# Eight rounds of 128 rows in one TensorE loop, with an unpacked head per round

## The chip, the cores and the metric

The kernel runs on one core of a Trainium2 chip. The metric is the device time of one execution in microseconds, the median of the runs shown. Five engines work side by side: TensorE (PE; its weight loads are PEld in the profile), VectorE (DVE), ScalarE (ACT), GpSimd (POOL) and SyncE (SP), which here issues the large transfers.

## What is computed

The first layers of a chess evaluation net, over 1024 positions. Two sparse feature matrices of 1024 x 5128 are multiplied by one weight matrix of 5128 x 128; a bias, a mix by side to move and a small head follow.

```python
w = w_in @ W_ft + b_ft
b = b_in @ W_ft + b_ft
l0 = us * jnp.concatenate([w, b], axis=1) + them * jnp.concatenate([b, w], axis=1)
l0 = jnp.clip(l0, 0.0, 1.0)
l1 = jnp.clip(l0 @ W1 + b1, 0.0, 1.0)      # 256 -> 32
l2 = jnp.clip(l1 @ W2 + b2, 0.0, 1.0)      # 32 -> 32
return l2 @ Wo + bo                        # 32 -> 1
```

All of it is float32. The two feature matrices are 42 MB, W_ft is 2.6 MB.

## The kernel before

**Tiling.** The 5128 features are 40 tiles of 128 (on the partitions) and a remainder of 8. The rows are taken in four groups of 256; a group's columns are 256 rows of w_in and 256 of b_in, 512 in all. The first three groups are multiplied as 512-column matmuls into one bank of `ft` each, the last as two halves of 256 columns.

**The stream.** `x_ring` holds the 40 tiles of one group (10.5 MB). SyncE (L188 to L202) issues the transfers in parts of 4 to 8 tiles and, for the last group, in pieces down to half a tile (`CUTS`); from the second group on each waits in `tiles_free` until the tiles it overwrites are converted by VectorE and summed by ScalarE.

**Exact products.** W_ft is split once by VectorE into a high and a low part (`split_weights`, L369 to L379: mask, copy, subtract, each over 4 tiles, ten times, between the converts of the first group). Every x tile is converted to the fp32r type into `x_unit`, a ring of 5 buffers of 1024 columns (`convert`, L385), and multiplied by both parts (L282 and L283). `converted` counts the units for TensorE and SyncE, `unit_used` gives buffers back. ScalarE sums the low halves of all x elements (L257); only if a sum isn't zero, a second path at the end redoes the work in float32. With the inputs here it isn't taken.

**Mix and head.** When a group's sums are complete, VectorE makes four operations beside the next group (`mix`, L400, L402, L405 and L409: product with us, product with them, sum, clip). The head follows on TensorE at three places of the next group: `add_bias` (L293) and `layer` (L303, L307, L310), with VectorE's clips and copy (L414, L418, L422) between. The head is packed: 64 columns for 256 rows, in four blocks of 32 outputs over the 128 partitions, so layer 0 is eight matmuls into four column blocks, and layers 1 and 2 have block-diagonal weights that GpSimd builds at the start. These matmuls are float32, which the profile shows as two records each.

**The sums' start.** The remainder features and the bias go in by one float32 matmul per bank (`begin_sums`, L290), all five ahead of the first data.

**Order.** Each engine has its own program and they meet in semaphores. TensorE and VectorE run group 0 as straight code, groups 1 and 2 in a loop, and group 3 as straight code with its own unit list (`HALF_UNITS`). After the last matmul VectorE mixes the last half, the head follows, and SyncE stores 1024 results (L205).

Of the kernel before, what the change touches and what calls it, by code (L numbers as in the profile page):

```python
# [12 lines left out]
F32 = mybir.dt.float32  # L14
# [9 lines left out]
P = 128  # L24
# [11 lines left out]
T = 8  # L36
SLOTS = TILES // T
UT = 2
UNIT = UT * GC
UNITS = TILES // UT  # L40
BUFFERS = 5
HIGH_BITS = 0xFFFFF000
WT = 4


MIXES = FULL + 2

CUTS = (0, 8, 16, 24, 32, 40, 48, 56, 62, 67, 71, 74, 76, 78, 79, 80)  # L50
PIECES = list(zip(CUTS, CUTS[1:]))


def half_units():

    out = []
    for k, (a, b) in enumerate(PIECES):
        n = -(-(b - a) // (2 * UT))
        step = -(-(b - a) // n)
        out += [(s, min(s + step, b), k) for s in range(a, b, step)]  # L60
    return out


HALF_UNITS = half_units()
FIRST_HALF = sum(b <= TILES for _, b, _ in HALF_UNITS)


HEAD_AT = (4, 6, 8)
CLIP_AFTER = (6, 8, 11)
MIX_AFTER = (1, 3)  # L70
HALF_MIX_AFTER = (13, 15)


Q = P // L2
# [5 lines left out]
SMALL = WR_AT + L1  # L80

FIRST_CUTS = (0, 4, 8, 16, 24, 32, 40)
FIRST = list(zip(FIRST_CUTS, FIRST_CUTS[1:]))

PART_CUTS = (0, 8, 16, 24, 32, 36, 40)
PARTS = list(zip(PART_CUTS, PART_CUTS[1:]))


WHOLE_PARTS = PARTS[:-2] + [(PART_CUTS[-3], PART_CUTS[-1])]
CHECKS = len(FIRST) + (FULL - 1) * len(PARTS) + len(PIECES)  # L90
W_CUTS = (0, 8, 40)
W_FIRST = list(zip(W_CUTS, W_CUTS[1:]))


def build(nc, x_main, x_last, x_rem, w_main, small, biases, sides, out):
    with ExitStack() as ctx:
# [436 lines left out]
```

## Time and profile before

| | us |
|---|---|
| median of 3 runs | 119.18 (119.10 to 119.31) |
| the profiled execution | 119.13 |
| its span on the core | 117.40 |
| PE busy | 93.7 |
| PEld busy | 71.9 |
| DVE busy | 77.1 |
| ACT busy | 78.2 |

The span runs from the first to the last record on the core; about 1.7 us of the execution lie around it. Busy times overlap between the engines. The DMA queues moved 44.85 MB, at a mean of 382 GB/s over the span. A PE record shows when a matmul starts; its end is modelled and overlaps the next record, so distances between starts are the price of a matmul in a stream.

### The profile page before, as it was taken

Reading aid. Unit: us, or ns where it says so; the run is one execution under the profiler, and the core shown is the slowest. Engines: PE = TensorE matmul, PEld = TensorE weight load, DVE = VectorE, ACT = ScalarE, POOL = GpSimd, SP = SyncE. Lnnn points to the kernel's source line nnn. Section 1 sums busy time; section 2 is a strip of 40 time slices with the busy share of each in tenths; the row PEclk is TensorE's granted clock in tenths of the full one; section 3 lists DMA queues with packets and bytes.
Section 4 is the critical chain, followed back from the end, with each engine's and each line's share of the span. In section 5 each row is a group of like instructions: output and inputs, shape, how many; then the busy total and the mean of one; then the engine's idle time right before and its main releaser. Section 6 shows DMA issues by size and latency. Waiting matters only on the chain.

```text
span 117.4 us, 1570 instructions
## 1 busy us (share of the span) xinstructions
PE 93.7 (80%) x516; PEld 71.9 (61%) x516; DVE 77.1 (66%) x152; ACT 78.2 (67%) x67; POOL 4.7 (4%) x15
## 2 busy tenths in 40 slices
PE   0004995798888894999989697999999999999951
PEld 0003653575555583767558475676689899899940
DVE  1355062999999996563835698366658955497561
ACT  0433060959669592966959669696998888699900
POOL 1330700000000000000000000000000000000000
PEclk9999999689999999999999999999999999999999
DMA  3999999999999999999999999999999999999100
GB/s 66 420 399 419 416 438 413 436 436 419 436 419 436 436 419 422 419 430 430 436 430 419 424 436 436 430 394 427 422 419 424 413 419 422 414 407 358 43 0 10
DMA packets 5123, 44.85 MB, mean 382 GB/s; under 512 B 598, under 2 KB 987, under 8 KB 1915
## 3 DMA queue, kind: packets, MB, share of 16 engines
q1 hardware_dynamic: 4904, 44.57, 90.9%
q10 hardware_dynamic: 212, 0.19, 0.8%
q8 instruction: 4, 0.07, 0.2%
q14 instruction: 3, 0.02, 0.1%
HBM read 44.75 MB, written 0.00 MB: 381 GB/s over the span
## 4 chain that ended last, share of the span: by engine, by line
DMA 50%; PE 24%; DVE 16%; issue 5%; SPq 2%; ACT 0%; DVEq 0%; ACTq 0%
DMA x_ring<-x_main 50%; PE ft L282 11%; PE ft L283 10%; DVE x_unit L385 8%; DVE w_low L379 3%; DVE w_cut L375 1%; DVE w_high L378 1%; PE bc L293 1%; SPq L192 1%; DVE mixed L405 1%; PE bc L303 1%; SPq L191 1%; PE bc L307 1%; PE bc L310 1%; DVE by_them L402 1%
## 5 line engine op out<-in xcount | busy, mean ns | idle before, releaser
L257 ACT ACTIVATE low_copy<-x_ring 128x2048 uint8<-128x2048 uint16 (+7 forms) x33 | 74.9, 2269 | 29.1 <-DMA x_ring<-x_main 26.3
L282 PE MATMUL ft<-x_unit,w_high 128*128 128x512 f32 (+1 forms) x200 | 71.6, 374 | 9.4 <-DVE x_unit L385 9.1
L283 PE MATMUL ft<-x_unit,w_low 128*128 128x512 f32 (+1 forms) x200 | 68.3, 358 | 0.0
L385 DVE CAST x_unit<-x_ring 128x1024 fp32r<-128x1024 f32 (+3 forms) x84 | 51.7, 663 | 24.2 <-DMA x_ring<-x_main 17.7
L282 PEld LDWEIGHTS ft<-x_unit,w_high 128*128 128x128 f32 x200 | 39.1, 196 | 22.3 <-DVE x_unit L385 6.7
L283 PEld LDWEIGHTS ft<-x_unit,w_low 128*128 128x128 f32 x200 | 39.3, 197 | 4.5
L290 PE MATMUL ft<-xr_sb,small_sb 9*128 9x512 f32 (+1 forms) x10 | 2.1, 947 | 10.5 <-DMA xr_sb<-x_rem 10.5
L290 PEld LDWEIGHTS ft<-xr_sb,small_sb 9*128 9x128 f32 x10 | 1.2, 313 | 10.6 <-issue 10.4
L379 DVE TENSOR_TENSOR w_low<-w_sb,w_cut 128x512 fp32r<-128x512 f32 x10 | 6.8, 684 | 0.0
L375 DVE TENSOR_SCALAR w_cut<-w_sb 128x512 uint32<-128x512 uint32 x10 | 4.2, 421 | 3.5 <-DMA w_sb<-w_main 3.5
L257 ACT ACTIVATION_READ_ACCUMULATOR low_copy<-x_ring 128x1 f32 (+1 forms) x33 | 6.2, 187 | 0.0
L378 DVE CAST w_high<-w_cut 128x512 fp32r<-128x512 f32 x10 | 4.3, 428 | 0.3
L293 PEld LDWEIGHTS bc<-ones_row,bias_sb 1*128 1x128 f32 (+1 forms) x24 | 2.6, 148 | 2.7 <-issue 2.1
L293 PE MATMUL bc<-ones_row,bias_sb 1*128 1x64 f32 (+1 forms) x24 | 4.2, 265 | 0.0
L257 ACT ACT_TABLE_LOAD x1 | 1.3, 1283 | 4.1 <-issue 4.1
L400 DVE TENSOR_TENSOR by_us<-ft,ut 128x512 f32 (+2 forms) x5 | 2.9, 579 | 1.2 <-PE ft L283 1.2
L405 DVE TENSOR_TENSOR mixed<-by_us,by_them 128x512 f32<-128x512 f32 (+1 forms) x5 | 2.9, 583 | 0.1
L402 DVE TENSOR_TENSOR by_them<-ft,ut 128x512 f32 (+2 forms) x5 | 2.9, 574 | 0.0
L414 DVE TENSOR_SCALAR l<-bc 128x64 f32<-128x64 f32 x4 | 0.9, 223 | 2.9 <-PE bc L303 2.9
L418 DVE TENSOR_SCALAR l<-bc 128x64 f32<-128x64 f32 x4 | 0.9, 224 | 2.7 <-PE bc L307 2.7
L243 POOL PARTITION_BROADCAST ut<-sides_sb x1 | 2.3, 2294 | 5.1 <-DMA sides_sb<-sides 5.1
L303 PE MATMUL bc<-l,small_sb 128*32 128x64 f32 x64 | 1.8, 225 | 0.9 <-DVE l L409 0.9
(23 smaller groups left out, 12.5 us busy)
## 6 DMA issues: line engine op xcount, KB each, us to landing
x_ring<-x_main SPq DMA_DIRECT2D x13, 2048.0 KB, 21.2
x_ring<-x_last SPq DMA_DIRECT2D x7, 1024.0 KB, 18.5
x_ring<-x_main SPq DMA_DIRECT2D x4, 1024.0 KB, 16.7
w_sb<-w_main SPq DMA_DIRECT2D x1, 2048.0 KB, 11.6
x_ring<-x_last SPq DMA_DIRECT2D x1, 768.0 KB, 19.9
x_ring<-x_last SPq DMA_DIRECT2D x1, 640.0 KB, 20.0
w_sb<-w_main SPq DMA_DIRECT2D x1, 512.0 KB, 4.2
x_ring<-x_last SPq DMA_DIRECT2D x1, 512.0 KB, 20.9
```

Of the source, the lines that this page charges most:

```text
L257: nc.scalar.activation(low_copy[:, buf, 0:b - a], low, ACT.Copy, accum_out=place).then_inc(checked, 1)
L282: nc.tensor.matmul(bank, w_high[:, w0 + t], x[:, t], start=False, stop=False)
L283: mm = nc.tensor.matmul(bank, w_low[:, w0 + t], x[:, t], start=False, stop=stop and t == tiles - 1)
L290: nc.tensor.matmul(bank, small_sb[rows, WR_AT:WR_AT + L1], xr_sb[rows, a:b], start=True, stop=False)
L293: nc.tensor.matmul(head_sums(i), head_bias[i], ones_row[:, :], start=True, stop=False)
L303: mm = nc.tensor.matmul(sums[L2 * q:L2 * q + L2], w1[side], x, start=False, stop=side == 1)
L375: nc.vector.tensor_scalar(w_cut[:, i % 2].bitcast(U32), w.bitcast(U32), HIGH_BITS, None, ALU.bitwise_and).then_inc(w_masked, 1)
L378: nc.vector.tensor_copy(high, w_cut[:, i % 2]).then_inc(w_split, 1)
L379: nc.vector.tensor_tensor(low, w, w_cut[:, i % 2], ALU.subtract).then_inc(w_split, 1)
L385: nc.vector.tensor_copy(x_unit[:, buf, 0:b - a], x_ring[:, a:b]).then_inc(converted, 1)
L402: nc.vector.tensor_tensor(them, rows(bank), side(1), ALU.mult).then_inc(mix_step, 1)
L405: nc.vector.tensor_tensor(rows(mixed[:, 0:2 * n]), us, them[:, :, ::-1], ALU.add).then_inc(mix_step, 1)
```

## The change

The rows are taken in eight rounds of 128, with 256 columns each (`RR`, `RC`). TensorE runs all eight in one nested loop over `half` and `bank`: the starting matmul, 13 steps of 1 to 4 tiles, and the head of the round before at steps 3, 5 and 7 (in round 0 on buffers that GpSimd has set to 1). VectorE's unit is 4 tiles of 256 columns, the same 1024 elements as before; in round 0 it splits weights before each of the ten units. It runs rounds 0 and 1 and the last two as straight code and the four between in a loop of two pairs. `x_ring` now holds two rounds, the same bytes as a group before, and the parts and pieces of the transfers are cut in 256-column tiles.

The head isn't packed: 128 columns and 32 outputs in every layer. Layer 0 has a bias matmul and two matmuls; the biases of layers 1 and 2 are one more weight row against a row of ones, so each is one matmul. The mix has one product operation over 512 elements (both sides), a sum and a clip over 256. The remainder lies in one set of 128 partitions, set to 1 beforehand (2048 columns, 512 before), and its matmul uses all of them. The four transfers of the remainder are one, us and them come in as 16 parts of 512 B, and the transfer of the biases and GpSimd's block copies are gone. The output is one row of 1024.

The core of the diff:

```diff
-GR = 256
-GC = 2 * GR
-GROUPS = ROWS // GR
-FULL = GROUPS - 1
-HR = GR // 2
-HC = GC // 2
+RR = 128
+RC = 2 * RR
+ROUNDS = ROWS // RR
+LAST = ROUNDS - 1
+PAIRS = ROUNDS // 2
+HALF = ROUNDS // 2
...
+UT = 4
+BUFFERS = 5
...
+STEP_CUTS = (0, 4, 8, 12, 16, 20, 24, 28, 32, 34, 36, 38, 39, 40)
+STEPS = list(zip(STEP_CUTS, STEP_CUTS[1:]))
+N = len(STEPS)
+
+
+HEAD_AT = (3, 5, 7)
+MIX_AFTER = (1, 2)
+CLIP_AFTER = (5, 7, 8)
...
+FIRST_CUTS = (0, 8, 16, 32, 48, 64, 80)
+FIRST = list(zip(FIRST_CUTS, FIRST_CUTS[1:]))
+PART_CUTS = (0, 16, 32, 48, 56, 64, 72, 76, 80)
+PARTS = list(zip(PART_CUTS, PART_CUTS[1:]))
+CUTS = (0, 8, 16, 24, 32, 40, 48, 56, 64, 68, 72, 74, 76, 78, 79, 80)
+PIECES = list(zip(CUTS, CUTS[1:]))
...
+    return sum(a < tile for a, _ in STEPS) + sum(TILES + a < tile for a, _ in STEPS)
...
+            def bring(g, a, b, landed):
+                sp.dma_start(x_ring[:, RC * a:RC * b], x_main[g, :, RC * a:RC * b]).then_inc(landed, 16)
...
-            for g in range(GROUPS):
-                act.dma_start(xr_sb[32 * g:32 * g + REM, :], x_rem[:, GC * g:GC * g + GC]).then_inc(rem_landed, 16)
-            act.dma_start(sides_sb[:, :], sides).then_inc(sides_landed, 16)
-            act.dma_start(bias_sb[:, :], biases).then_inc(biases_landed, 16)
+            act.dma_start(xr_sb[0:REM, :], x_rem).then_inc(rem_landed, 16)
+            act.dma_start(row_sb[:, :].rearrange("o (k n) -> o k n", k=SPREAD), row[:, :, 0:ROW]).then_inc(row_landed, 16)
...
-                    for q in range(Q):
-                        for side in range(2):
-                            x = l0[:, side].rearrange("p (h q r) -> p h q r", q=Q, r=HR // Q)[:, :, q]
-                            mm = nc.tensor.matmul(sums[L2 * q:L2 * q + L2], w1[side], x, start=False, stop=side == 1)
-                    mm.then_inc(h1_done, 1)
...
+                    nc.tensor.matmul(sums, small_sb[0:1, B1_AT:B1_AT + L2], ones_row[:, :], start=True, stop=False)
+                    pe.wait_ge(l0_ready, s + 1)
+                    nc.tensor.matmul(sums, small_sb[:, W1_AT[0]:W1_AT[0] + L2], l0[:, 0], start=False, stop=False)
+                    nc.tensor.matmul(sums, small_sb[:, W1_AT[1]:W1_AT[1] + L2], l0[:, 1], start=False,
+                                     stop=True).then_inc(h1_done, 1)
...
-                    nc.tensor.matmul(sums, w2_sb[:, :], l1[:, :], start=False, stop=True).then_inc(h2_done, 1)
+                    nc.tensor.matmul(sums, small_sb[:, W2_AT:W2_AT + L3], l1[:, :], start=True,
+                                     stop=True).then_inc(h2_done, 1)
                 if i == 2:
                     pe.wait_ge(l2_ready, s + 1)
-                    nc.tensor.matmul(sums, wo_sb[:, :], l2[:, :], start=False, stop=True).then_inc(hy_done, 1)
+                    nc.tensor.matmul(sums, small_sb[:, WO_AT:WO_AT + 1], l2[:, :], start=True,
+                                     stop=True).then_inc(hy_done, 1)
...
-            for g in range(FULL):
-                begin_sums(ft[:, g], g)
-            for h in range(2):
-                begin_sums(half_bank(h), FULL, HC * h, HC * h + HC)
-            for u in range(UNITS):
-                if u % (WT // UT) == 0:
-                    pe.wait_ge(w_split, 2 * (u // (WT // UT)) + 2)
-                multiply(ft[:, 0], u, u % BUFFERS, UT * u, UT, GC, u == UNITS - 1)
+            pe.wait_ge(rem_landed, 16)
             pe.wait_ge(ones_set, 3)
-            pe.wait_ge(biases_landed, 16)
-            pe.wait_ge(blocks_set, 2 * Q)
-            with pe.Fori(1, FULL) as r:
-                for u in range(UNITS):
-                    multiply(ft[:, r], UNITS * r + u, u % BUFFERS, UT * u, UT, GC, u == UNITS - 1)
-                    if u in (5, 9, 13):
-                        add_bias((u - 5) // 4)
-                        layer((u - 5) // 4, r - 1, r)
-
-            for j, (a, b, _) in enumerate(HALF_UNITS):
-                h = a // TILES
-                multiply(half_bank(h), UNITS * FULL + j, j % BUFFERS, a - h * TILES, b - a, HC, b % TILES == 0)
-                if j in HEAD_AT:
-                    add_bias(HEAD_AT.index(j))
-                    layer(HEAD_AT.index(j), FULL - 1, FULL)
-            pe.wait_ge(y_ready, FULL)
-            for i in range(3):
-                add_bias(i)
-            layer(0, FULL, MIXES)
+            with pe.Fori(0, 2) as half, pe.Fori(0, HALF) as bank:
+                sums = ft[:, bass.ds(bank * (2 * RC) + half * RC, RC)]
+                begin_sums(sums, bank * RC + half * (HALF * RC))
+                for j, (a, b) in enumerate(STEPS):
+                    if a % UT == 0:
+                        pe.wait_ge(w_split, 2 * (a // UT) + 2)
+                    pe.wait_ge(converted, bank * N + half * (HALF * N) + j + 1)
+                    for t in range(a, b):
+                        x = x_unit[:, t // UT % BUFFERS, RC * (t % UT):RC * (t % UT) + RC]
+                        nc.tensor.matmul(sums, w_high[:, t], x, start=False, stop=False)
+                        mm = nc.tensor.matmul(sums, w_low[:, t], x, start=False, stop=t == TILES - 1)
+                    mm.then_inc(unit_used, 1)
+                    if j in HEAD_AT:
+                        layer(HEAD_AT.index(j), bank + half * HALF)
...
+            def buffer_free(u, r):
+
+                if u >= BUFFERS:
+                    dve.wait_ge(unit_used, N * r + sum(a < UT * (u - BUFFERS + 1) for a, _ in STEPS))
+                else:
+                    dve.wait_ge(unit_used, N * (r - 1) + sum(a < UT * (u + BUFFERS + 1) for a, _ in STEPS))
+
+            def convert(half, a, b):
+
+                to = x_unit[:, a // UT % BUFFERS, RC * (a % UT):RC * (a % UT) + RC * (b - a)]
+                at = TILES * half
+                nc.vector.tensor_copy(to, x_ring[:, RC * (at + a):RC * (at + b)]).then_inc(
+                    converted, sum(a <= c < b for c in STEP_CUTS))
...
+                    sums = ft[:, bass.ds(at, RC)].rearrange("p (k s r) -> p k s r", k=1, s=2)
+                    of = ut[:, :, bass.ds(row, RR)].rearrange("p k (s r) -> p k s r", s=1)
+                    nc.vector.tensor_tensor(by_side[:, :, :].rearrange("p k (s r) -> p k s r", s=2),
+                                            sums.to_broadcast([P, 2, 2, RR]), of.to_broadcast([P, 2, 2, RR]),
+                                            ALU.mult).then_inc(mix_step, 1)
                 if i == 1:
-                    nc.vector.tensor_tensor(them, rows(bank), side(1), ALU.mult).then_inc(mix_step, 1)
+                    dve.wait_ge(mix_step, 2 * m + 1)
+                    them = by_side[:, 1].rearrange("p (s r) -> p s r", s=2)
+                    nc.vector.tensor_tensor(mixed[:, :].rearrange("p (s r) -> p s r", s=2),
+                                            by_side[:, 0].rearrange("p (s r) -> p s r", s=2), them[:, ::-1],
+                                            ALU.add).then_inc(mix_step, 1)
                 if i == 2:
-                    dve.wait_ge(mix_step, 3 * m + 2)
-                    nc.vector.tensor_tensor(rows(mixed[:, 0:2 * n]), us, them[:, :, ::-1], ALU.add).then_inc(mix_step, 1)
...
+            def round_before(u, r, at):
+
+                if u == MIX_AFTER[0]:
+                    dve.wait_ge(unit_used, N * r)
+                    mix(0, r - 1, at, (r - 1) * RR)
+                if u == MIX_AFTER[1]:
+                    mix(1, r - 1)
+                    mix(2, r - 1)
+                if u == CLIP_AFTER[0]:
+                    clip_l1(r)
+                if u == CLIP_AFTER[1]:
+                    clip_l2(r)
+                if u == CLIP_AFTER[2]:
+                    copy_y(r, (r - 1) * RR)
+
+            for half in range(2):
                 for u in range(UNITS):
-                    if UT * u in PART_CUTS:
-                        dve.wait_ge(x_landed[PART_CUTS.index(UT * u)], 16 * r)
-                    convert(UNITS * r + u, u % BUFFERS, UNIT * u, UNIT * (u + 1))
-                    if u == 3:
-                        dve.wait_ge(unit_used, UNITS * r)
-                        for i in range(4):
-                            mix(i, r - 1, ft[:, r - 1], (r - 1) * GR, GR)
-                    if u == 7:
-                        clip_l1(r - 1)
-                    if u == 11:
-                        clip_l2(r - 1)
-                    if u == 15:
-                        copy_y(r - 1, r - 1)
-
...
+                    if half == 0:
+                        split_weights(u)
+                    if TILES * half + UT * u in FIRST_CUTS:
+                        dve.wait_ge(first_landed[FIRST_CUTS.index(TILES * half + UT * u)], 16)
+                    if half == 1 or u >= BUFFERS:
+                        buffer_free(u, half)
+                    convert(half, UT * u, UT * u + UT)
+                    if half == 1:
+                        if u == 0:
+                            dve.wait_ge(ut_spread, 1)
+                        round_before(u, 1, place(0))
...
```

## Rows read from the trace of the kernel before

**Rows 1.** The page: busy times, and the DMA row of its 40 slices.

```profile
PE 93.7 (80%) x516; PEld 71.9 (61%) x516; DVE 77.1 (66%) x152; ACT 78.2 (67%) x67; POOL 4.7 (4%) x15
...
DMA  3999999999999999999999999999999999999100
```

**Rows 2.** Timeline (start us, us, engine, line): ScalarE and VectorE at two landings.

```profile
35.22 3.62 ACT L257 ACTIVATE low_copy<-x_ring 128x4096 uint8<-128x4096 uint16 x1 [1.18 <-DMA x_ring<-x_main]
...
109.20 1.52 DVE L385 CAST x_unit<-x_ring 128x512 fp32r<-128x512 f32 x4 [0.26 <-DMA x_ring<-x_last]
```

**Rows 3.** The chain that ended last (start us, us, what), its end.

```profile
111.58 0.42 DVE by_us L400
...
113.72 0.24 DVE l L414
...
115.07 0.21 DVE y_sb L422
```

**Rows 4.** Timeline of PE from 94 us: head steps, 256-column stream, last matmul.

```profile
94.50 0.28 PE L283 MATMUL ft<-x_unit,w_low 128*128 128x256 f32 x1
94.71 0.43 PE L293 MATMUL bc<-ones_row,bias_sb 1*128 1x64 f32 x2
95.07 0.45 PE L303 MATMUL bc<-l,small_sb 128*32 128x64 f32 x16
95.45 0.38 PE L282 MATMUL ft<-x_unit,w_high 128*128 128x256 f32 x1
95.67 0.28 PE L283 MATMUL ft<-x_unit,w_low 128*128 128x256 f32 x1
...
100.03 0.28 PE L283 MATMUL ft<-x_unit,w_low 128*128 128x256 f32 x1
100.24 0.27 PE L293 MATMUL bc<-ones_row,bias_sb 1*4 1x64 f32 x2
100.44 0.28 PE L310 MATMUL bc<-l,wo_sb 128*4 128x64 f32 x2
...
100.87 0.28 PE L283 MATMUL ft<-x_unit,w_low 128*128 128x256 f32 x1
...
108.06 0.28 PE L283 MATMUL ft<-x_unit,w_low 128*128 128x256 f32 x1
...
111.26 0.28 PE L283 MATMUL ft<-x_unit,w_low 128*128 128x256 f32 x1
```

**Rows 5.** Timeline of PE, 512-column matmuls up to the end of the loop.

```profile
83.92 0.39 PE L283 MATMUL ft<-x_unit,w_low 128*128 128x512 f32 x1
...
88.93 0.39 PE L283 MATMUL ft<-x_unit,w_low 128*128 128x512 f32 x1
89.16 0.28 PE L282 MATMUL ft<-x_unit,w_high 128*128 128x256 f32 x1
```

**Rows 6.** Groups by form (busy us, mean ns): the float32 matmuls.

```profile
L290 PE MATMUL ft<-xr_sb,small_sb 9*128 9x512 f32 x6 | 2.1, 1132 | 10.5 <-DMA xr_sb<-x_rem 10.5
L290 PE MATMUL ft<-xr_sb,small_sb 9*128 9x256 f32 x4 | 2.1, 670 | 0.0
...
L310 PE MATMUL bc<-l,wo_sb 128*4 128x64 f32 x8 | 1.1, 219 | 0.3 <-DVE l L418 0.3
```

**Rows 7.** Timeline of VectorE in the first group: converts and splits.

```profile
20.53 1.29 DVE L385 CAST x_unit<-x_ring 128x1024 fp32r<-128x1024 f32 x2 [2.20 <-DMA x_ring<-x_main]
...
26.95 0.42 DVE L375 TENSOR_SCALAR w_cut<-w_sb 128x512 uint32<-128x512 uint32 x1
...
28.35 1.29 DVE L385 CAST x_unit<-x_ring 128x1024 fp32r<-128x1024 f32 x2
29.56 0.42 DVE L375 TENSOR_SCALAR w_cut<-w_sb 128x512 uint32<-128x512 uint32 x1
```

**Rows 8.** Groups by form: a product over 512 elements.

```profile
L400 DVE TENSOR_TENSOR by_us<-ft,ut 128x512 f32 x2 | 1.4, 682 | 0.0
```

**Rows 9.** By stretch, busy: PE, PEld, DVE, ACT, POOL; granted clock, DMA share, GB/s.

```profile
20.00:24.00 4.00, 2.63 (x6) 2.16 (x7) 3.43 (x7) 3.47 (x1) 0.00 (x0) 0.65 1.00 426
```

More of the change, by code:

```diff
@@ L27 @@
 L1, L2, L3 = 128, 32, 32
-GR = 256
-GC = 2 * GR
-GROUPS = ROWS // GR
-FULL = GROUPS - 1
-HR = GR // 2
-HC = GC // 2
+RR = 128
[4 more added lines that the diff above has]
+HALF = ROUNDS // 2
 TILES = FEATS // P
 REM = FEATS - TILES * P
[L36 to L39, printed above, removed]
+PLACES = 2 * TILES
+HIGH_BITS = 0xFFFFF000
+UT = 4
+BUFFERS = 5
 UNITS = TILES // UT
[L41 to L74, printed above, removed]
+STEP_CUTS = (0, 4, 8, 12, 16, 20, 24, 28, 32, 34, 36, 38, 39, 40)
[4 more added lines that the diff above has]
+CLIP_AFTER = (5, 7, 8)
 W1_AT = (0, L2)
@@ L79, with steps_to, build @@
 WR_AT = WO_AT + 1
[L80 to L90, printed above, removed]
+B1_AT = WR_AT + L1
+SMALL = B1_AT + L2
 W_CUTS = (0, 8, 40)
 W_FIRST = list(zip(W_CUTS, W_CUTS[1:]))
-def build(nc, x_main, x_last, x_rem, w_main, small, biases, sides, out):
+FIRST_CUTS = (0, 8, 16, 32, 48, 64, 80)
[4 more added lines that the diff above has]
+PIECES = list(zip(CUTS, CUTS[1:]))
+WHOLE_CUTS = (0, 16, 32, 48, 64, 80)
+WHOLE_PARTS = list(zip(WHOLE_CUTS, WHOLE_CUTS[1:]))
+BESIDES = [c for c, (a, _) in enumerate(PARTS) if a not in WHOLE_CUTS]
+CHECKS = len(FIRST) + (PAIRS - 2) * len(PARTS) + len(PIECES)
+SPREAD = 16
+ROW = 2 * ROWS // SPREAD
+ROW_PITCH = ROW + 16
+def steps_to(tile):
+    return sum(a < tile for a, _ in STEPS) + sum(TILES + a < tile for a, _ in STEPS)
+def build(nc, x_main, x_rem, w_main, small, row, out):
     with ExitStack() as ctx:
@@ L273, in _ @@
                 act.wait_ge(checked, i - 1)
[L274 removed]
+                sum_low(k % 2, a, b, low_sums[:, i:i + 1])
         @block.tensor
         def _(pe):
[L278 to L285 removed]
@@ new lines, in _ @@
+            with dve.Fori(1, PAIRS - 1) as g:
+                for half in range(2):
+                    for u in range(UNITS):
+                        if TILES * half + UT * u in PART_CUTS:
+                            dve.wait_ge(x_landed[PART_CUTS.index(TILES * half + UT * u)], 16 * g)
+                        buffer_free(u, 2 * g + half)
+                        convert(half, UT * u, UT * u + UT)
+                        at, then = place(1 + half), place(3 + half)
+                        round_before(u, 2 * g + half, (then - at) * g + 2 * at - then)
@@ new lines, in _ @@
+            for half in range(2):
+                for u in range(UNITS):
+                    buffer_free(u, ROUNDS - 2 + half)
+                    for k, (a, b) in enumerate(PIECES):
+                        begin, end = max(a - TILES * half, UT * u), min(b - TILES * half, UT * u + UT)
+                        if begin < end:
+                            dve.wait_ge(piece_landed[k], 16)
+                            convert(half, begin, end)
+                    round_before(u, ROUNDS - 2 + half, place(ROUNDS - 3 + half))
```

313 lines of the change are left out of this document (115 added, 198 removed).

## The prediction

> **What bounds the kernel now.** I read the page first. The DMA row of the slices stands at nine tenths or more almost to the end, so the x stream is the first suspect, and TensorE is busy in 80% of the span [rows 1]. The landings confirm the stream: the last part of the first group is there at 35.22 us and the last piece of the last group at 109.20 [rows 2], so 73.98 us for three groups, 24.7 us for 512 columns over 40 feature tiles, or 12.3 us for what the change calls a round. The chain of waits then shows where this stops being the whole story: the end hangs on TensorE's last matmul, after which mix, clip, head and output follow [rows 3], and the PE timeline shows 256-column matmuls without a hole from 100.87 to 108.06 [rows 4]. So the stream sets the pace for most of the span, but TensorE is close behind it and is the engine that ends last. What matters is how much TensorE time a round of 128 rows needs against 12.3 us, and when TensorE gets out of the first round.
>
> The reader is to see three prices. A 512-column matmul follows the one before after (88.93 - 83.92) / 22 = 0.228 us [rows 5]. A 256-column one follows after (108.06 - 100.87) / 60 = 0.120 us [rows 4]. And an inserted head step costs the main stream the distance of the second main matmul behind it from the last one ahead of it, less two normal distances (0.24): layer 0 costs 95.67 - 94.50 - 0.24 = 0.93 us, layer 2 costs 100.87 - 100.03 - 0.24 = 0.60 us [rows 4].
>
> **The change part by part.**
>
> *Matmuls.* Before: 240 of 512 columns and 160 of 256, 240 x 0.228 + 160 x 0.120 = 73.9 us. After: 640 of 256 columns, 76.7 us, so 9.58 us a round (80 x 0.120). That is 2.8 us more, none of it hidden if TensorE is the bound. The Trainium skill ("TensorE: Matmul & The Clock Gate", Back-to-back issue gap) puts a warm matmul at N/2.4 + 2.5 ns, which would be 109 ns here and 8.7 us a round. The 60 distances of 0.120 us speak against it; the measured price is used, and what the rule would give is a rival below.
>
> *fp32 matmuls.* Each is two records. The pair of L310 lasts 0.28 us, one record 0.219 [rows 4, 6]: the second begins 0.06 us after the first, the price of streaming 64 columns. So 128 columns are 0.11 us and 256 are 0.22 us a record. The first-group rows bound this from above: 512 columns against 256 are 1132 - 670 = 462 ns a record at the half clock that TensorE still had there, 0.23 us at full clock [rows 6].
>
> *Head per round.* The old layer 0 has 16 records on four column groups, which overlap: from 95.07 to the next main matmul are only 0.38 us [rows 4], that is about 0.23 for 15 starts and 0.15 for the end and the change of operands. Not packed, there are 4 records of 128 columns behind one another: 3 x 0.11 + 0.11 + 0.10 = 0.54, 0.16 more. The bias pair takes 0.36 before [rows 4] and 0.11 + 0.11 + 0.12 = 0.34 after. Layer 0 is then 0.93 + 0.16 - 0.02 = 1.07 us. Layers 1 and 2 lose their bias pair (100.44 - 100.24 = 0.20) and stream 128 columns for 64: 0.60 - 0.20 + 0.11 = 0.51 us each. Sum 2.09 us a round; per 256 rows that is 4.2 us where before about 2.3 stood (layer 1 between the other two). The Trainium skill (the same page, Part 3) says that matmuls on different column groups run concurrently; the 16 records in 0.45 us agree [rows 4], so giving the packing up has a price.
>
> *The starting matmul.* It was ahead of all data and is now in the loop, on 128 rows and 256 columns: two records of 0.22 us. Of layer 2's 0.60 us, 0.40 are the frame of one pair with 64 columns; two records longer by 0.165 each give 0.73 us a round.
>
> *Round price.* 9.58 + 2.09 + 0.73 = 12.40 us. From below: 9.58 and the bare streams (10 head records x 0.11, 2 x 0.22) give 11.1. From above: the loop now jumps back eight times. No row shows a jump under a TensorE that is never idle; the nearest are the rows of L282 over the exit of the old loop, 88.93 to 89.16, an ordinary distance [rows 5], and at worst I allow 0.5 us, the size of one more head pair. Nearest to the case is the exit row, so I take nothing for it. The waits on converted units: copy_y waits for layer 2, and behind it on VectorE stands the convert of the round's last unit. hy_done comes about 0.6 us behind the last matmul of step 7 (0.21 to the pair, 0.11, and the 0.3 from there to the copy), the copy takes about 0.2 (0.21 with 64 columns [rows 3]), the convert 0.69, so the unit is there at 1.5; TensorE wants it at 1.5 to 1.6 (0.51 for layer 2, 8 x 0.12 for step 8). That is a tie; I take 0.05 us. T = 12.45 us a round, against 12.3 of the stream.
>
> *The first round.* It is paced by VectorE, as before, but all ten weight splits now fall to its 80 matmuls. Before, one split and two converts take 29.56 - 26.95 = 2.61 us, the two converts 29.56 - 28.35 = 1.21, so a split is 1.40 and a split with one convert 2.00 us [rows 7]. The third landing is at 20.53 [rows 7] and in bytes the landings are cut as before; tiles 16 to 19 are converted then (0.61), and five times 2.00 follow: 31.1 us. TensorE's last step is 8 x 0.12 and a start of 0.2 behind: **32.3 us**. The second round's data have landed by 35.22 [rows 2], three us later, and VectorE needs only 0.61 a unit for them, so from 32.3 on TensorE has work without end.
>
> *VectorE otherwise.* The product op writes 512 elements: 0.68 us by the row of the same size [rows 8]; the sum and the clip have half its elements, I estimate below 0.5 each, and the three small ops have 128 columns where 0.24 stands for 64 [rows 3], about 0.3 each. That is 2.5 us and with ten converts of 0.61 us 8.6 of 12.4. The mix stands behind the wait for the end of the round before, with two units converted ahead and 0.73 + 16 x 0.12 = 2.6 us of TensorE work against 0.3 + 0.6 + 0.61: hidden. If that cover went, each round would lose about 1 us. ScalarE sums the same elements in parts of the same size or somewhat smaller: two more starts a pair, hidden under the stream.
>
> *Queues.* A part is issued when its old tiles are converted and summed. VectorE runs about 10 us behind the landings now (44.8 against 35.2 for the end of round 1), of the 24.7 us that the ring holds; the stream keeps going. The larger memset ahead of ScalarE's DMAs delays the rest rows and the sides by about 1.5 us; both are needed only with the first converts or after 31 us. The sides in 16 parts and the smaller GpSimd work are off the path: nothing.
>
> *The tail.* Layer 0 has 4 records of 0.11 for 16 starts of 0.015 (+0.2), each of the three small ops has 128 columns (+0.06 each over the 0.21 to 0.24 of before), layer 2 streams longer (+0.05 to 0.1), the one product op is as long as the two: **+0.4 us** on the 6.1 us from the last matmul's start (111.26) to the end of the span [rows 3, 4].
>
> *Sum.* 32.3 + 7 x 12.45 = 119.45 for TensorE's end; less 0.12, plus 6.1 and 0.4: span 125.8. Around the span lie 119.13 - 117.40 = 1.73 us; the profiled run is within 0.05 of the median of 119.18. **Predicted: 127.6 us.**
>
> **The rivals.**
>
> *The stream still ends last (faster).* If a round cost TensorE no more than (110.2 - 32.3) / 7 = 11.1 us, each piece would be multiplied as it lands. The last landing (about 109.7) with a convert of 0.29, a start and two matmuls ends at 110.3, where TensorE ended at 111.4 before: -1.1 + 0.4, **118.5 us**. For it: the bare streams alone come to just 11.1. Against it: the changes between operand kinds are in every head row of the trace.
>
> *Cheaper changes (slower, less).* With the head and the start at about 2.1 us a round in place of 2.8, T = 11.7: **122.4 us**.
>
> *Matmuls at the rule's distance.* Every distance at 0.109 in place of 0.120 takes 0.9 us off a round: **121.4 us**. This is the rule of the Trainium skill's page named above. The rows speak against it.
>
> *TensorE's clock.* In the stretch from 20 to 24 us the granted clock is 0.65 [rows 9], behind 2.20 us in which VectorE, and TensorE with it, waited for the third landing [rows 7]. In the new first round TensorE works 0.96 of each 2.0 us. If it falls to 1.2 GHz near the end of it, the last step costs 1.0 us more and the next microseconds run at half rate, 1 to 2 us more: **129.5 us**.
>
> *The loop issues late.* If a jump or a wait on a register uncovers 0.5 to 1 us a round, T = 13.2: **132.9 us**.
>
> *It does not do what it says.* If the loop ran its eight rounds but VectorE's mix blocked TensorE, it would give the same 1 us a round; it is counted in the last one.
>
> **How the numbers follow.** Forecast 0.56 (125.0 to 128.8 by T from 12.1 to 12.6), clock 0.17, cheaper changes 0.12, late issue 0.07, the rule's distance 0.02, stream last 0.06. The range from 124.0 to 131.5 takes in the forecast, the clock and the near side of the rest, and leaves out about 0.2. About 0.2% is what a measurement of this kernel can tell from no change. Faster is the case of the stream (0.06), and between it and the next there is 0.03 for no change.
>
> **What would show it.** In the new profile: the first 256-column step of round 1 at about 33 us; then PE without holes, each round 12.3 to 12.6 us from one starting matmul to the next; 0.12 us between main matmuls; layer 0 at 1.07 and the others at 0.51; x landed by 110 while TensorE goes on to about 119; idle of ScalarE and VectorE at the end released by PE. Wrong would be a round of 11.1 us or less, holes put down to DMA after 60 us, or a PE that leaves the first round well before 32 us.

## The result, and the profile after

| | before | after |
|---|---|---|
| median, us | 119.22 (4 runs, 119.1 to 119.31) | 127.44 (4 runs, 127.2 to 127.94) |
| ratio, 95% interval | | 1.0693 [1.0671, 1.0715] |
| profiled execution; span | 119.13; 117.4 | 127.20; 125.4 |
| start of TensorE's last main matmul | 111.26 | 119.05 |
| from there to the end of the span | 6.1 | 6.35 |

The change costs 8.2 us; 127.6 was predicted. The page of the changed kernel, busy times and DMA row, against [rows 1]:

```profile
PE 107.8 (86%) x748; PEld 93.6 (75%) x748; DVE 84.1 (67%) x169; ACT 79.0 (63%) x75; POOL 3.1 (3%) x8
...
DMA  4999999999999999999999999999999999800000
```

The stream is done five slices before the end, where it reached almost to it before. TensorE is busy 14 us longer and alone sets the end. By stretch (busy us of PE, PEld, DVE, ACT, POOL; granted clock, DMA share, GB/s), 40 us from the middle:

```profile
60.00:100.00 40.00, 39.77 (x298) 34.95 (x297) 26.17 (x51) 33.07 (x32) 0.00 (x0) 1.00 1.01 422
```

The timeline of PE: the end of the first round, one head, the last unit of a round with the next starting matmul (L247), the boundary in the middle of the kernel, and the last main matmul, against [rows 4]:

```profile
32.58 0.28 PE L280 MATMUL ft<-x_unit,w_low 128*128 128x256 f32 x1
32.82 0.69 PE L247 MATMUL ft<-xr_sb,small_sb 128*128 x2
...
33.47 0.28 PE L280 MATMUL ft<-x_unit,w_low 128*128 128x256 f32 x1
...
37.05 0.28 PE L280 MATMUL ft<-x_unit,w_low 128*128 128x256 f32 x1
37.26 0.40 PE L253 MATMUL hd<-ones_row,small_sb 1*32 1x128 f32 x2
37.59 0.41 PE L255 MATMUL hd<-l,small_sb 128*32 128x128 f32 x2
...
38.37 0.28 PE L280 MATMUL ft<-x_unit,w_low 128*128 128x256 f32 x1
...
41.05 0.28 PE L280 MATMUL ft<-x_unit,w_low 128*128 128x256 f32 x1
...
42.48 0.28 PE L280 MATMUL ft<-x_unit,w_low 128*128 128x256 f32 x1
42.69 0.38 PE L264 MATMUL hd<-l,small_sb 128*1 128x128 f32 x2
...
43.23 0.28 PE L280 MATMUL ft<-x_unit,w_low 128*128 128x256 f32 x1
...
43.94 0.28 PE L280 MATMUL ft<-x_unit,w_low 128*128 128x256 f32 x1
44.05 0.38 PE L279 MATMUL ft<-x_unit,w_high 128*128 128x256 f32 x1
44.27 0.28 PE L280 MATMUL ft<-x_unit,w_low 128*128 128x256 f32 x1
...
69.63 0.28 PE L280 MATMUL ft<-x_unit,w_low 128*128 128x256 f32 x1
70.14 0.69 PE L247 MATMUL ft<-xr_sb,small_sb 128*128 x2 [0.23 <-issue]
...
70.78 0.28 PE L280 MATMUL ft<-x_unit,w_low 128*128 128x256 f32 x1
...
119.05 0.28 PE L280 MATMUL ft<-x_unit,w_low 128*128 128x256 f32 x1
```

Seven rounds take 119.05 - 32.58 = 86.47 us, 12.35 each; first main matmul to first main matmul they are 12.26, 12.29, 12.77, 12.29, 12.34 and 12.20 us. Only the third, over the boundary at 70 us, stands out. A main matmul costs (42.48 - 41.05) / 12 = 0.119. Layer 0 costs 38.37 - 37.05 - 0.24 = 1.08, layer 2 43.23 - 42.48 - 0.24 = 0.51, layer 1 (40.04 to 40.81) 0.53.

Two things in these rows were hardly in the sum. From 44.05 to 44.27 TensorE restarts after a late unit, 0.10 us longer than a plain distance; in rounds 2 to 5 (round 0 is the first) two distances are longer there, as in 56.20, 56.40, 56.62, and the restart costs 0.18. And at 70.14 TensorE waits on nothing but its own instructions. VectorE's timeline at the late unit:

```profile
43.11 0.28 DVE L367 COPY y_sb<-hd 1x128 f32<-1x128 f32 x1 [1.53 <-PE hd L264]
43.32 1.88 DVE L334 CAST x_unit<-x_ring 128x1024 fp32r<-128x1024 f32 x3
```

VectorE waits 1.53 us ahead of copy_y, and the first convert behind it (about 0.63 of the 1.88) ends at 43.95; TensorE wants its unit at 44.06 at the latest, with the weights' load before that.

### The profile page after: what moved, and what is told of

Read it like the earlier page. It is cut to its first block, busy times and chain, and to the rows that moved or that the text cites. A ratio compares the mean times of both kernels' runs of the same rounds, so it can differ in the third digit from the quotient of the medians.

```text
span 125.4 us, 2175 instructions
## 1 busy us (share of the span) xinstructions
PE 107.8 (86%) x748; PEld 93.6 (75%) x748; DVE 84.1 (67%) x169; ACT 79.0 (63%) x75; POOL 3.1 (3%) x8
## 4 chain that ended last, share of the span: by engine, by line
PE 71%; DMA 14%; DVE 10%; SPq 2%; issue 1%; DVEq 0%
PE ft L279 31%; PE ft L280 27%; DMA x_ring<-x_main 14%; DVE x_unit L334 3%; PE ft L247 3%; DVE w_low L321 3%; PE hd L260 2%; PE hd L255 2%; PE hd L264 2%; PE hd L253 2%; PE hd L256 1%; DVE w_cut L317 1%; DVE w_high L320 1%; SPq L173 1%; SPq L178 1%
## 5 line engine op out<-in xcount | busy, mean ns | idle before, releaser
L224 ACT ACTIVATE low_copy<-x_ring 128x2048 uint8<-128x2048 uint16 (+4 forms) x37 | 75.6, 2044 | 29.0 <-DMA x_ring<-x_main 29.0
L279 PE MATMUL ft<-x_unit,w_high 128*128 128x256 f32 x320 | 87.8, 310 | 3.6 <-DVE x_unit L334 3.5
L280 PE MATMUL ft<-x_unit,w_low 128*128 128x256 f32 x320 | 82.2, 292 | 0.0
L279 PEld LDWEIGHTS ft<-x_unit,w_high 128*128 128x128 f32 x320 | 64.0, 200 | 10.8 <-DVE x_unit L334 5.1
L280 PEld LDWEIGHTS ft<-x_unit,w_low 128*128 128x128 f32 x320 | 64.4, 201 | 0.3
L334 DVE CAST x_unit<-x_ring 128x1024 fp32r<-128x1024 f32 (+2 forms) x83 | 54.0, 686 | 4.3 <-DMA x_ring<-x_main 4.1
L247 PE MATMUL ft<-xr_sb,small_sb 128*128 x16 | 5.7, 442 | 9.8 <-DMA xr_sb<-x_rem 9.5
L247 PEld LDWEIGHTS ft<-xr_sb,small_sb 128*128 128x128 f32 x16 | 2.6, 203 | 10.1 <-issue 10.1
L359 DVE TENSOR_SCALAR l<-hd 32x128 f32<-32x128 f32 x8 | 2.2, 279 | 10.2 <-PE hd L256 10.2
L342 DVE TENSOR_TENSOR by_side<-ft,ut 128x512 f32<-128x512 f32 (+1 forms) x8 | 5.5, 692 | 2.7 <-PE ft L280 2.4
L363 DVE TENSOR_SCALAR l<-hd 32x128 f32<-32x128 f32 x8 | 2.2, 279 | 6.9 <-PE hd L260 6.9
L255 PE MATMUL hd<-l,small_sb 128*32 128x128 f32 x18 | 3.9, 300 | 1.2 <-DVE l L353 1.2
L260 PE MATMUL hd<-l,small_sb 128*32 128x128 f32 x18 | 3.7, 285 | 0.3 <-DVE l L359 0.3
```

The lines of the kernel that those rows point to most:

```text
L224: nc.scalar.activation(low_copy[:, buf, 0:RC * (b - a)], low, ACT.Copy, accum_out=place).then_inc(checked, 1)
L247: nc.tensor.matmul(bank, small_sb[:, WR_AT:WR_AT + L1], xr_sb[:, bass.ds(at, RC)], start=True, stop=False)
L255: nc.tensor.matmul(sums, small_sb[:, W1_AT[0]:W1_AT[0] + L2], l0[:, 0], start=False, stop=False)
L260: nc.tensor.matmul(sums, small_sb[:, W2_AT:W2_AT + L3], l1[:, :], start=True, stop=True).then_inc(h2_done, 1)
L279: nc.tensor.matmul(sums, w_high[:, t], x, start=False, stop=False)
L280: mm = nc.tensor.matmul(sums, w_low[:, t], x, start=False, stop=t == TILES - 1)
```

## The experiments

### Is the stream still part of the time?

`a_half_stream` moves half the bytes of each x transfer from the third round on (old values of the ring are multiplied in place of the rest); what ScalarE, VectorE and TensorE do stays the same.

```
-  sp.dma_start(x_ring[:, RC * a:RC * b], x_main[g, :, RC * a:RC * b])
+  b = b if g == 0 else a + (b - a) / 2
+  sp.dma_start(x_ring[:, RC * a:int(RC * b)], x_main[g, :, RC * a:int(RC * b)])
```

> The changed kernel, with half the bytes of every x transfer from the third round on left out (old values of the ring are multiplied in their place); all instructions and waits stay. Theory: TensorE's 12.4 us a round sets the time, so it stays at 127.4, within 0.5. Rival, the stream or its contention still counts: 126 or less, down to 122.

Measured: 127.54 us, ratio 1.0688 [1.0656, 1.0721]. The stream has no share left in the new kernel's time.

`b_half_stream` does the same to the kernel before.

```
-  sp.dma_start(x_ring[:, GC * a:GC * b], x_main[r, :, a:b]...)
+  sp.dma_start(x_ring[:, GC * a:GC * (a + (b - a) // 2)], x_main[r, :, a:a + (b - a) // 2]...)
```

> The kernel before, with half the bytes of every x transfer from the second group on left out. Theory: the stream held it; TensorE alone needs 2 x (80 x 0.228 + 2.3) + 160 x 0.12 + 2.3 = 62.6 us from 41 us on, so its last matmul ends at 103.6 in place of 111.4 and the time is 111.4. Rival, TensorE held this one too: 119 as before.

Measured: 113.05 us, 0.949 [0.9463, 0.9517]. VectorE's first product of groups 0 to 2 (timeline) and TensorE's last main matmul:

```profile
42.28 0.68 DVE L400 TENSOR_TENSOR by_us<-ft,ut 128x512 f32 x1
...
62.91 0.69 DVE L400 TENSOR_TENSOR by_us<-ft,ut 128x512 f32 x1 [0.44 <-PE ft L283]
...
83.29 0.69 DVE L400 TENSOR_TENSOR by_us<-ft,ut 128x512 f32<-128x512 f32 x1 [1.73 <-PE ft L283]
```

```profile
105.12 0.28 PE L283 MATMUL ft<-x_unit,w_low 128*128 128x256 f32 x1
```

The stream did hold this kernel, though it ends 1.65 us above the 111.4 of the theory. Without the stream's limit a group of 256 rows takes 20.6 and 20.4 us, not 24.7. Two rounds of the new kernel are 24.7 us, the stream's own pace: the room is gone. What it was worth shows in the lag behind the landings. TensorE's last matmul over the first 256 rows in the kernel before, and ScalarE at the landing of these rows in the new one (timelines):

```profile
41.28 0.39 PE L283 MATMUL ft<-x_unit,w_low 128*128 128x512 f32 x1
```

```profile
35.57 3.62 ACT L224 ACTIVATE low_copy<-x_ring 128x4096 uint8<-128x4096 uint16 x1 [1.18 <-DMA x_ring<-x_main]
```

The kernel before is 6.1 us behind the landing here (41.28 against 35.22 [rows 2]), the new one 9.4 us (44.98 against 35.57). The old kernel catches up: its last main matmul is 2.1 us behind the start of VectorE's converts of the last pieces (111.26 against 109.20). The new one never does: its transfers are over at about 110, and it is some 9 us behind at the end as well.

So the 7.8 us between the two last main matmuls (119.05 and 111.26) arise in two parts. 3.7 us are there after the first 256 rows (44.98 and 41.28): the old kernel multiplied a tile's 512 columns as soon as its weights were split, while the new one has the whole second round, 12.4 us of TensorE's work, behind the last split. The other 4.1 us come in the rest, where the old kernel needs 70.0 us at the stream's pace and the new one 74.1 at TensorE's.

The 4.2 us more of TensorE's time per 256 rows are, by the rows: matmuls 160 x 0.119 - 80 x 0.228 = 0.8, head 2 x 2.12 less the old head's 2.3 = 1.9, two starting matmuls 0.9, and two late units and jumps 0.5; sum 4.1. Against one another the half-stream kernels differ by 14.5 us, of which the comparison of the full kernels shows 8.2. TensorE's two short waits early in the last group (units at 91.31 and 93.57) stay in this run (85.24 and 87.50), so they belong to VectorE's mix and not to the landings.

### The terms of a round, one by one

`a_no_head` has no head steps and no clips of the old round in the loop; only the last round's head is left, and y of the seven others is not computed.

```
-  if j in HEAD_AT:
-      layer(HEAD_AT.index(j), bank + half * HALF)
...
-  if u == CLIP_AFTER[0]: clip_l1(r)
-  if u == CLIP_AFTER[1]: clip_l2(r)
-  if u == CLIP_AFTER[2]: copy_y(r, (r - 1) * RR)
```

> The changed kernel without the head inside the rounds (its matmuls, clips and copies for the first seven rounds are left out; the mixes and the last head stay). Theory: a round costs TensorE 12.4 - 2.1 = 10.3 us, less than the 12.3 of the stream, so the stream ends last and the time is 118.5 (118 to 119.2), not the 112.7 that 7 x 2.1 would give. Rival, the head is hidden: 127.

Measured: 120.01 us, 1.0065 [1.0043, 1.0086]. Rounds without 2.12 us of head would bring TensorE to 119.05 - 7 x 2.12 = 104.2; the last main matmul starts at 111.87. The stream is the floor, but 1.5 us higher than I had put it (118.5). ScalarE at the landing of tiles 16 to 23 of the last round, and TensorE from these tiles on:

```profile
105.32 1.91 ACT L224 ACTIVATE low_copy<-x_ring 128x2048 uint8<-128x2048 uint16 x1 [0.48 <-DMA x_ring<-x_main]
```

```profile
106.14 0.38 PE L279 MATMUL ft<-x_unit,w_high 128*128 128x256 f32 x1
...
111.87 0.28 PE L280 MATMUL ft<-x_unit,w_low 128*128 128x256 f32 x1
```

The piece is there at 105.3, its tiles are multiplied from 106.14 on, and from there TensorE goes through 48 matmuls without a wait. In this run not the last landing sets the end, but the last large piece's landing and the pace of what is behind it: 24 tiles at 0.24 are 5.7 us.

`a_no_start` leaves out the starting matmul (the remainder's eight features and the bias are missing from the sums).

```
-  begin_sums(sums, bank * RC + half * (HALF * RC))
...
-  nc.tensor.matmul(sums, w_high[:, t], x, start=False, stop=False)
+  nc.tensor.matmul(sums, w_high[:, t], x, start=t == 0, stop=False)
```

> The changed kernel without the starting matmul of each round (the remainder features and the bias are left out; the first main matmul starts the sums). Theory: its 0.50 to 0.65 us are on TensorE's path seven times: 127.4 - 3.9 = 123.5. Rival, it only fills time in which the loop jumps and registers are set: 126.5 or more.

Measured: 125.29 us, 1.0517 [1.0481, 1.0553], between the two expectations. Only 0.30 us a round went, because something else shows in its place. At the end of round 0 and in the middle of the kernel:

```profile
32.66 0.28 PE L279 MATMUL ft<-x_unit,w_low 128*128 128x256 f32 x1
32.96 0.38 PE L278 MATMUL ft<-x_unit,w_high 128*128 128x256 f32 x1
...
68.94 0.28 PE L279 MATMUL ft<-x_unit,w_low 128*128 128x256 f32 x1
69.49 0.38 PE L278 MATMUL ft<-x_unit,w_high 128*128 128x256 f32 x1 [0.27 <-DVE x_unit L333]
```

The distance over the jump is 0.30 and 0.55 here, not 0.12; at the five other boundaries it is 0.12 to 0.15. (The row names VectorE at 69.49, but that unit's convert was over by about 68.5.) And in three rounds TensorE now waits 0.14 to 0.19 us at tile 12, whose convert stands behind the mix: the starting matmul had covered part of the mix.

`a_copy_late` puts copy_y behind the convert of the round's last unit and computes everything.

```
-CLIP_AFTER = (5, 7, 8)
+CLIP_AFTER = (5, 7, 9)
```

> The changed kernel with the copy of y one unit later (behind the convert of the round's last unit instead of ahead of it). Theory: the last unit then is there in time and the 0.1 us that TensorE loses at it (43.94 to 44.27 for two distances of 0.12) goes, seven times: 126.8. Rival, the tie is harmless: 127.4.

Measured: 125.80 us (5 runs), 1.0557 [1.0543, 1.0572]: 1.64 us off for the place of one copy, more than twice what I expected. The timeline at the last unit and the boundary:

```profile
44.70 0.28 PE L279 MATMUL ft<-x_unit,w_high 128*128 128x256 f32 x1
44.82 0.28 PE L280 MATMUL ft<-x_unit,w_low 128*128 128x256 f32 x1
...
45.54 0.28 PE L280 MATMUL ft<-x_unit,w_low 128*128 128x256 f32 x1
45.66 0.59 PE L247 MATMUL ft<-xr_sb,small_sb 128*128 x2
45.90 0.47 PE L279 MATMUL ft<-x_unit,w_high 128*128 128x256 f32 x1
```

The restart at the last unit is gone, and rounds 2 to 7 are 12.10 us each, the one over 70 us too. The starting matmul now begins 0.12 behind the last main matmul, and the boundary costs 0.43 (45.54 to the second main matmul at 46.21, less 0.24). From the end of round 0 to the last main matmul it is 84.92 us for 86.47, 1.55 less. By the rows of the changed kernel 0.90 of that are the late units, and 0.48 the boundary at 70 us (0.91 for 0.43); the others, but for the first, had cost 0.43 to 0.50. So the place of the copy delayed more than the one unit: in the middle of the kernel the jump came too late as well. That the queue of issued instructions runs empty behind the wait is my reading of it, which no row names. VectorE's own loop turns at the same place, but the starting matmul waits for nothing of VectorE's.

`a_split_light` takes most of each weight split away: w_high is converted from w_sb, and both main matmuls of a tile use it (the sums lack the low part's accuracy).

```
-  nc.vector.tensor_scalar(w_cut..., w..., HIGH_BITS, None, ALU.bitwise_and).then_inc(w_masked, 1)
-  dve.wait_ge(w_masked, i + 1)
-  nc.vector.tensor_copy(high, w_cut[:, i % 2]).then_inc(w_split, 1)
-  nc.vector.tensor_tensor(low, w, w_cut[:, i % 2], ALU.subtract).then_inc(w_split, 1)
+  nc.vector.tensor_copy(high, w).then_inc(w_split, 2)
```

> The changed kernel with a weight split of one cast (mask and low part are left out; the second matmul of each tile takes the high part again). Theory: the lead of the stream in the first round is lost one for one at the end. VectorE's part falls from 2.0 to 1.05 us a unit, but TensorE starts at half clock and has the round's own head in it; from the changed kernel's step 4 (22.3 us) on its own work ends the round at 30.8 in place of 32.7: 125.5. Rival A, VectorE alone sets that round: 28.5 us, 123.3. Rival B, the first round does not count: 127.4.

Measured: 124.88 us, 1.0493 [1.0476, 1.051], between the theory and rival A. TensorE leaves the first round 4.1 us earlier (29.03 for 33.16), so VectorE did pace it. Here TensorE's own work ends it, without a wait from 21.65 us on, but at 0.12 us a matmul, and about 2 us earlier than the theory, which had it start at half clock. Rounds 1 and 3 then take 13.0 and 13.3 us (12.3 and 12.8 in the changed kernel), waiting for landings, and 2.6 us are left.

`a_light_start_copy` makes the last three edits together, and lacks the low part of the weights and the starting matmul.

> The new kernel with three edits at once: the weights are not split (one convert, both matmuls use it), the starting matmul is left out (the remainder's 8 features are missing from the sums; the first main matmul of a round clears the bank), and copy_y stands behind the last convert. Part of the computation is missing, so only its time is read. Alone the three gave 124.88, 125.29 and 125.80 against 127.44: -2.6, -2.2 and -1.6. If TensorE's work is the bound throughout, the savings add up: 121.1 us, with rounds of 11.8. Rival: the x stream is a floor. The kernel without head steps came to 120.01 with rounds short enough to wait for landings; then this one ends no lower than 120.0, its last rounds show idle time of TensorE put down to the converts of late pieces, and its rounds are as long as the landings (12.2). With the first round done about 4 us earlier the rounds could also wait for the stream from the start and the end still lie at 120 to 121: then the sum of the savings is not reached, 121.3 to 122.

Measured: 122.28 us, 1.0273 [1.0253, 1.0293]. The savings do not add up (121.1), nor is it the floor of 120; it is the third case, rounds that wait for the stream from the start, 0.3 us above its upper end. The rounds are 13.40, 11.80, 12.82, 11.93, 11.94 and 11.71 us. In the first and third of them TensorE waits for units that have just landed (42.19 is the last such wait of the first), and the boundary at 66.7 us has neither a starting matmul nor a late unit:

```profile
42.19 0.38 PE L278 MATMUL ft<-x_unit,w_high 128*128 128x256 f32 x1 [0.38 <-DVE x_unit L329]
...
66.69 0.28 PE L279 MATMUL ft<-x_unit,w_high 128*128 128x256 f32 x1
66.81 0.28 PE L278 MATMUL ft<-x_unit,w_high 128*128 128x256 f32 x1
```

Over this jump, in the middle of the kernel, the distance is 0.12, where it was 0.55 in the kernel without the starting matmul and with the copy early. In `a_copy_late` and `a_copy_packed` the same boundary costs 0.43 like the others; in the four kernels with the starting matmul, the heads and the copy early it costs 0.86 to 0.92. So the price of the jump in the middle is shown to depend on copy_y's place. The jump at the end of round 0 is another case: its distance is 0.26 here and 0.30 there.

### Packed or not

`a_packed_head` gives the new kernel the old head on 32 columns and four column groups, with the bias pair of each layer; everything is computed. The core of the edit, the setup left out:

```
-  nc.tensor.matmul(sums, small_sb[:, W1_AT[0]:...], l0[:, 0], start=False, stop=False)
-  nc.tensor.matmul(sums, small_sb[:, W1_AT[1]:...], l0[:, 1], start=False, stop=True)
+  nc.tensor.matmul(sums, head_bias[i], ones_row[:, :], start=True, stop=False)
+  for q in range(Q):
+      for side in range(2):
+          nc.tensor.matmul(sums[L2 * q:L2 * q + L2], small_sb[:, W1_AT[side]:...],
+                           l0[:, side, RQ * q:RQ * q + RQ], start=False, stop=side == 1)
```

> The changed kernel with the head packed again, for 128 rows: 32 columns in four column groups, block-diagonal weights and bias matmuls as before. Theory: the price is the number of heads, not the packing. Each step keeps its fixed part: 0.93, 0.77 and 0.60 us by the rows of before, less about 0.03 each for the shorter streams, 2.2 us a round against 2.12 measured unpacked: 128.0 (127.4 to 128.4). Rival, unpacking is the price: 1.15 us a round, 7 x 0.97 less, 120.6.

Measured: 125.89 us, 1.0564 [1.0548, 1.058], and both expectations missed: it is 1.55 us faster than the unpacked head.

```profile
37.18 0.28 PE L305 MATMUL ft<-x_unit,w_low 128*128 128x256 f32 x1
37.39 0.40 PE L272 MATMUL hd<-ones_row,bias_sb 1*128 1x32 f32 x2
37.73 0.35 PE L277 MATMUL hd<-l,small_sb 128*32 128x32 f32 x16
...
38.23 0.28 PE L305 MATMUL ft<-x_unit,w_low 128*128 128x256 f32 x1
...
118.50 0.28 PE L305 MATMUL ft<-x_unit,w_low 128*128 128x256 f32 x1
```

Layer 0 costs 0.81 for 1.08, layer 1 0.75 for 0.53, layer 2 0.49 for 0.51: 2.05 for 2.12 us a round (2.2 expected), so the packing is nearly a draw on TensorE. The last main matmul is 0.55 us earlier, and the tail is 124.2 - 118.5 = 5.7 us for 6.35, since the three small operations of VectorE are 0.18 to 0.19 us long for 0.28 and layer 0 is shorter. These two are the 1.2 us between the profiled executions; the medians are 1.55 apart. I had counted the bias pairs and not the tail.

`a_copy_packed` joins that head with the late copy.

> The new kernel with copy_y behind the last convert (alone 125.80, -1.64) and the head packed on four column groups as in the kernel before (alone 125.89, -1.55). Both compute everything. If the two savings are of different things (a wait for the last unit's convert in each round; layer 0's records and the tail's 128-column operations), they add up: 124.3 us, with rounds of 12.0. Rival: the packed head also hid part of that wait (its copy_y is shorter), so that together they give less than the sum: 124.7 to 125.2.

Measured: 124.58 us, 1.0461 [1.0431, 1.049]; rounds of 12.03 us, a last main matmul at 117.0. That is 2.9 of the 3.2 us of the two alone, between the two expectations; with runs from 124.18 to 125.03 it cannot tell them apart.

### Could the kernel before be faster?

`b_head_early` moves the last group's head steps one step forward, with their bias pairs ahead of the first; `b_early_fine` also cuts the pieces at 44, 52, 59 and 65 (four cuts; the expectation says five). Both compute everything.

```
-HEAD_AT = (4, 6, 8)
-CLIP_AFTER = (6, 8, 11)
+HEAD_AT = (3, 5, 7)
+CLIP_AFTER = (5, 7, 10)
```

> The kernel before with the third group's head one unit list place earlier in the last group and its three bias matmuls together ahead of it, where TensorE waits for landings (0.24 us each at 91.3 and 93.6). Theory: from there on TensorE has no idle time, so what moves into the waits comes off the end: 0.2 to 0.5 us, 118.8. Rival, the end hangs on the last landings: 119.2.

> The kernel before, complete, with the last group's head steps one step earlier, its three bias pairs ahead of them (alone 119.17 against 119.22: nothing), and the last group's pieces cut finer (5 more cuts: 44, 52, 59, 65, and 8-tile pieces in halves; the units of the converts are the same). With the head steps early TensorE waited for the 8-tile piece near 103 us, a gap of about 0.6 us. If that piece's size was what gave the gain back, 118.4 to 118.8 us. Rival: the landings, not the pieces' size, hold the last group, or each additional transfer and low-bit sum costs as much: 119.1 to 119.4.

Measured: 119.17 us (11 runs), 1.0003 [0.9991, 1.0015], and 119.34 us (12 runs), 1.0023 [1.0013, 1.0034]. TensorE in the first, then in the second:

```profile
103.35 0.39 PE L282 MATMUL ft<-x_unit,w_high 128*128 128x256 f32 x1 [0.30 <-DVE x_unit L388]
```

```profile
108.07 0.39 PE L282 MATMUL ft<-x_unit,w_high 128*128 128x256 f32 x1 [0.48 <-DVE x_unit L388]
...
111.17 0.28 PE L283 MATMUL ft<-x_unit,w_low 128*128 128x256 f32 x1
```

What TensorE gains it gives back at a landing, and with finer pieces it only waits at a later one. The last main matmul stays where it was, and with the finer cuts the time is 0.2% longer. No complete kernel beat the kernel before.

## Why the prediction was right, and where it was not

*What bounds.* Right: the stream before, TensorE after. The two half-stream kernels show both (-6.1 us and nothing).

*Matmuls.* 9.58 us a round by 0.120; the rows give 0.119, 9.5. The rival at 0.109 falls: no stretch of either kernel comes near it. By that rule ("TensorE: Matmul & The Clock Gate" of the Trainium skill, Back-to-back issue gap, where it is the gap of the isolated matmul) a round would have been 0.8 us shorter.

*Head.* 1.07, 0.51 and 0.51 predicted, 1.08, 0.53 and 0.51 measured, from rows of another size.

*The starting matmul.* This term was too large: 0.73 predicted, 0.43 measured where nothing else is late (45.54 to 45.90 and a restart of 0.31, less 0.24). I had taken two records longer by 0.165 each at full length. The records do not show why this pair is cheaper.

*Jump and late unit.* This step failed in size: "That is a tie; I take 0.05 us" and "I take nothing" for the jump. Together they are 12.35 less 12.10, 0.25 us a round, and `a_copy_late` gives back 1.55 us in all seven. The tie's times were right (copy_y 0.63 us behind step 7's last matmul, 0.6 predicted), but the tie is lost: the restart costs 0.18 in most rounds, and the jump in the middle of the kernel 0.48 more. The two misses, -0.30 and +0.20, nearly cancel, so T came out at 12.35 for 12.45: that it is so close is in part luck.

*The first round.* Its end was predicted at 32.3; the last matmul starts at 32.58, so it ends at about 32.7. The third landing's converts began at 20.89 and not 20.53, and after them come VectorE's units, 2.00 us apart as priced.

*The tail.* +0.4 predicted, about +0.2 measured.

*Sum.* 32.58 + 86.47 + 6.35 = 125.4 for 125.8; the profiled run is 0.24 below its median, which makes 127.44 against 127.6.

*The clock.* The changed kernel's profile shows no drop in the granted clock. Those of `a_half_stream`, `a_copy_late` and others do; the first by stretch, and its VectorE at the third landing:

```profile
20.00:24.00 4.00, 4.00 (x18) 2.94 (x18) 3.16 (x7) 2.87 (x1) 0.00 (x0) 0.50 1.01 430
```

```profile
21.13 0.69 DVE L335 CAST x_unit<-x_ring 128x1024 fp32r<-128x1024 f32 x1 [0.81 <-DMA x_ring<-x_main]
```

Half of full speed is the 1.2 GHz level. The first round's last matmul started at 32.81 there and at 33.22 in `a_copy_late`, 0.23 and 0.64 later than in the changed kernel, but so did the converts of the third landing (21.13 and 21.54 for 20.89). From these converts to the last matmul it is 11.68 to 11.70 us in all seven kernels with the whole split, whatever the granted clock. The drop costs nothing; the rival had it at 1.9 us. VectorE's 2.00 us a unit hide a slow TensorE.

*The stream as the rival.* Its point T = 11.1 was passed in `a_no_head` (rounds 1 and 5, where TensorE hardly waits, take 10.0 us), and it gave 120.0, not 118.5. The step that failed is "each piece would be multiplied as it lands": the last landing is not the one that decides.

## What to carry to other kernels

Before adding work to the engine that is second, see what its room below the limit is used for: here 4.2 us more per 256 rows filled what the stream left, so a lag of over 9 us from the start was never made up, and the kernel became 7% slower. Look too at what lies behind one-time work: with half the columns a round, half of the first 256 rows' matmuls came behind the last weight split, 3.7 us later than before. Where two engines tie at a wait, treat the tie as lost and put what nobody waits for (a copy of results) behind what somebody does: one changed number gave back 1.6 us. For the end of a stream whose consumer is nearly as slow as the landings, take the landing of the last large piece plus the pace of the consumer over all tiles behind it, not the last landing.

## What the hardware showed that was not expected

A convert of 1024 columns took 2.79 us, for 0.69, while GpSimd's broadcast ran (timeline of the changed kernel):

```profile
10.51 2.36 POOL L212 PARTITION_BROADCAST ut<-row_sb  x1 [9.19 <-DMA row_sb<-row]
10.62 2.79 DVE L334 CAST x_unit<-x_ring 128x1024 fp32r<-128x1024 f32 x1
```

The Trainium skill ("Trainium Architecture — The Big Picture", What this means for kernel authors) calls the port pair that VectorE and GpSimd share an exclusive lock; the row agrees, since the convert ends 0.54 us behind the broadcast. In `a_half_stream` the convert began 0.22 us ahead of the broadcast (10.54 and 10.76) and took 0.69. It cost nothing here: VectorE still waited 0.80 us for the third landing at 20.89.

A loop's jump on TensorE was free in the three kernels with the late copy wherever TensorE had its unit, but for the first boundary (0.12 us between matmuls in `a_light_start_copy`). With the copy early it cost 0.4 to 0.5 us in the middle of the kernel, where the outer loop moves on (0.91 for 0.43 in the changed kernel: 69.63 to 70.78, less 0.24); in that kernel it cost at most 0.07 behind rounds 1, 2, 4, 5 and 6. At the end of round 0 it cost 0.03 to 0.28 us, in no order by the place of the copy; why is open.

In the first round 256-column matmuls are 0.213 us apart up to 25.67, the pace of the 1.2 GHz level, although the granted clock of 20 to 24 us is 1.00. The timeline, and the view by stretch:

```profile
25.03 0.41 PE L279 MATMUL ft<-x_unit,w_high 128*128 128x256 f32 x1
25.24 0.41 PE L280 MATMUL ft<-x_unit,w_low 128*128 128x256 f32 x1
```

```profile
20.00:24.00 4.00, 4.00 (x18) 2.94 (x18) 3.13 (x8) 3.11 (x1) 0.00 (x0) 1.00 1.02 434
```

A granted clock of 1.00 is no proof of full speed; the distances are.
